# Reordering around the last attention pair in a vision-tower kernel: second LayerNorm of two tiles earlier, two out projections later

## The chip, the cores and the metric

The kernel runs on one core of one Trainium2 chip. The metric is device time in microseconds of one execution, given as the median of the runs. Times inside the kernel are read from one profiled execution, in microseconds from the start of its span. TensorE is written PE where a row names it (PEld is its weight load), VectorE is DVE, ScalarE is ACT, GpSimd is POOL, and SPq is the queue from which SyncE starts DMAs.

## The reference, cut to what matters

Sixteen images give 576 tokens of width 256. They pass a transformer layer and then a mixture of eight experts:

```
h  = patches @ W
n1 = layernorm(h; g1, b1);  q, k, v = n1 @ Wqkv + bqkv;  q, k = rope(q), rope(k)
p  = softmax(causal(q k^T / 4))          # per image (36 tokens) and head (16 heads of width 16)
x2 = h + (p v) @ Wo + bo
n2 = layernorm(x2; g2, b2)
a  = x2 + gelu(n2 @ W1 + b1) @ W2 + b2   # MLP of width 1024
h  = layernorm(h + a)
h  = layernorm(h + gate * expert(h))     # each token to one of 8 experts
```

## The kernel before, in words

Everything is fp32 unless said. The 576 tokens are five tiles (0 to 4) of 128, 128, 128, 128 and 64 rows. Attention goes by eight pairs of images (0 to 7), 72 tokens each. Every engine runs its own hand-written list of instructions in the order in which it stands; semaphores tie the lists together. Nothing reorders them, so where a step stands in its engine's list decides when it can run.

Attention, per pair p:
- PE `scores(p)` (L595, L602), DVE `soft_in(p)` (maximum L965, difference L966), ACT `exps(p)` (L1214), PE `turn_probs(p)` (transposes, L617), ACT `copy_pT(p)` (L1221), PE `values(p)` (products with V L633, row sums L638; its semaphore is `av_mm`), DVE `soft_out(p)`: the quotient, a reciprocal (L973) and a product (L974) written to `oT`, which is the buffer `nT`; semaphore `oT_ready`.
- After the last pair's `values`, SyncE (L419 to L421) starts the loads of seven of the eight experts' weights, 2 MB each. The eighth is started (L425) after the whole up pass and after GpSimd's `hx_ready` has counted five.

Out projection and second LayerNorm, per tile i:
- PE `out_proj(i)` (L652): four fp32 matmul instructions of 256 columns into bank i, once the quotients of all pairs that the tile touches are there: 2, 4, 6, 8 and 8 pairs for tiles 0 to 4. Its semaphore is `wo_mm`.
- DVE `add_x2(i)`: waits for `wo_mm`, adds the residual (L981, `x2_ready`), then statistics (L885, L886).
- DVE `normalise(1, x2, lo, hi)`: one chain of nine small dependent instructions for all tiles lo to hi-1 together (L345 to L352), then one instruction for each tile (L895, `nrm_ready[1]`).
- PE `transpose_tile(1, i)` (L501), ACT `affine_T(1, i)` (L1182, scale and bias on the way from PSUM into `nT`, `nT_ready[1]`).

MLP:
- The up pass on PE has 16 blocks q (L690), each of four matmul instructions: q = 0 to 7 for tokens 0 to 255 (tiles 0 and 1), q = 8 to 15 for the other 320. Block q writes bank q % 4 and waits for `x2_ready` q + 1 when q < 4. The transposes of tiles 2, 3 and 4 stand in front of blocks 4, 5 and 6 and need that tile's `nrm_ready[1]`. ACT applies Gelu to each block (L1241).
- The down pass follows (L709), then the third LayerNorm (L1013 and after), router, gather and experts (L800, L819).
- While the up pass runs, DVE converts expert biases (L1001 to L1004), and GpSimd, once all five tiles are normalised, adds two terms to each tile of the residual (L1348, L1349, `hx_ready`), which L1013 reads.

The order on the two engines around the change is this, on PE:

```
values(PAIRS - 2)
turn_probs(PAIRS - 1)
out_proj(0)
values(PAIRS - 1)
for i in range(1, NT):
    out_proj(i)
```

and on DVE: quotient of pair 6, `add_x2(0)`, quotient of pair 7, `add_x2(1)`, `normalise` for tiles 0 and 1, `add_x2(2)` to `add_x2(4)`, `normalise` for tiles 2 to 4, biases.

Of the kernel before, what the change touches and what calls it, by code (L numbers as in the profile page):

```python
# [37 lines left out]
NT = len(TILES)  # L38
# [4 lines left out]
PAIRS = IMGS // 2  # L43
# [83 lines left out]
def tower(nc, xT_d, tokw_d, wqkv_d, wo_d, w1_d, w2_d, we_d, wr_d, rows_d, cols_d, eb_d, const_d, out_d):  # L127
    ctx = ExitStack()
    with ctx:
# [3 lines left out]
        def sem(name):  # L133
            return ctx.enter_context(nc.semaphore(name))
# [4 lines left out]
        def cst(name):  # L139
            return const[:, lay[name][0]:lay[name][1]]  # L140
# [13 lines left out]
        def carve(n):  # L154
            at[0] += n
            assert at[0] <= (E - RES) * EXP_W
            return early[:, at[0] - n:at[0]]
# [24 lines left out]
        x2 = carve(NT * D).rearrange("p (i c) -> p i c", i=NT)  # L182
# [104 lines left out]
        pT_ready = sem("pT_ready")  # L287
        av_mm = sem("av_mm")
        oT_ready = sem("oT_ready")
# [47 lines left out]
        def inverse_root(eng, link, vh, y, a, b, var):  # L337
            def square_times(out):
                if y.shape[1] == 1:
                    link(eng.scalar_tensor_tensor(out=out, in0=y, scalar=y, in1=vh, op0=ALU.mult, op1=ALU.mult))  # L340
                else:
                    link(eng.tensor_tensor(a, y, y, ALU.mult))
                    link(eng.tensor_tensor(out, a, vh, ALU.mult))

            link(eng.tensor_scalar(vh, var, EPS, -0.5 / 3.375 ** 2, ALU.add, ALU.mult))  # L345
            link(eng.tensor_scalar(y.bitcast(I32), vh.bitcast(I32), -0.5, float(0x5F3759DF - 0x40400000),
                                   ALU.mult, ALU.add))
            square_times(b)
            link(eng.scalar_tensor_tensor(out=a, in0=b, scalar=5.0 / 3.0, in1=b, op0=ALU.add, op1=ALU.mult))
            link(eng.scalar_tensor_tensor(out=y, in0=a, scalar=1.25, in1=y, op0=ALU.add, op1=ALU.mult))  # L350
            square_times(b)
            link(eng.scalar_tensor_tensor(out=y, in0=b, scalar=2.0 / 3.0, in1=y, op0=ALU.add, op1=ALU.mult))  # L352
# [139 lines left out]
        def _(pe):  # L492
            def transpose_tile(l, i):

                t0, n = TILES[i]
                b = bank[(1 if l == 2 else 5) + i % 2]
                pe.wait_ge(nrm_ready[l], i + 1)
                if i >= 2:
                    pe.wait_ge(nT_ready[l], i - 1)
                for k in range(KT):  # L500
                    last = pe.transpose(b[:, k * P:k * P + n], nrm[l][0:n, i, k * P:(k + 1) * P], ident[0:n, 0:n])  # L501
                last.then_inc(nT_mm[l], 1)
# [105 lines left out]
            def turn_probs(p):  # L608
                pe.wait_ge(prob_ready, p + 1)
                if p >= 1:  # L610
                    pe.wait_ge(pT_ready, p)
                else:
                    pe.wait_ge(nT_ready[0], NT)
                    pe.wait_ge(qT_ready, NT)
                    pe.wait_ge(km_ready, NT)
                for g in range(HP):
                    last = pe.transpose(bank45[0:HG * SEQ, g * P:(g + 1) * P],  # L617
                                        prob[:, p % 2, g * HG * SEQ:(g + 1) * HG * SEQ], ident)
                last.then_inc(pT_mm, 1)

            def values(p):
                b = bank[6 + p % 2]
                pe.wait_ge(pT_ready, p + 1)
                pe.wait_ge(vb_ready, p + 1)
                if p == 0:
                    pe.wait_ge(vt_ready, NT)
                if p >= 2:
                    pe.wait_ge(oT_ready, p - 1)
                same = cst("vmask")[0:HG * SEQ, 0:VW]
                for t in range(KT):  # L630
                    for im in range(2):
                        for g in range(4):
                            pe.matmul(b[g * VW:(g + 1) * VW, t * PW + im * SEQ:t * PW + (im + 1) * SEQ],  # L633
                                      vb[0:HG * SEQ, 2 * p + im, 4 * t + g, :],
                                      pT[0:HG * SEQ, p % 2, 4 * t + g, im * SEQ:(im + 1) * SEQ],
                                      start=True, stop=True)
                    for g in range(4):
                        last = pe.matmul(b[g * VW:(g + 1) * VW, (KT + t) * PW:(KT + t + 1) * PW], same,  # L638
                                         pT[0:HG * SEQ, p % 2, 4 * t + g, :], start=True, stop=True)
                last.then_inc(av_mm, 1)  # L640

            def out_proj(i):

                t0, n = TILES[i]
                if i == 0:
                    pe.wait_ge(mlp_in, 64)
                    pe.wait_ge(dif_ready, PAIRS)
                if i == 3:
                    pe.wait_ge(pT_ready, PAIRS)
                pe.wait_ge(oT_ready, -(-(t0 + n) // (2 * SEQ)))  # L650
                for k in range(KT):
                    last = pe.matmul(bank[i][0:n, 0:D], oT[:, k, t0:t0 + n], wo[:, k, :],  # L652
                                     start=(k == 0), stop=(k == KT - 1))
                last.then_inc(wo_mm, 1)
# [13 lines left out]
            values(PAIRS - 2)  # L668
            turn_probs(PAIRS - 1)
            out_proj(0)  # L670
            values(PAIRS - 1)
            for i in range(1, NT):
                out_proj(i)
            pe.wait_ge(oT_ready, PAIRS)
            transpose_tile(1, 0)
            transpose_tile(1, 1)

            for s, (h0, h1) in enumerate(PARTS):
                pe.wait_ge(nT_ready[1], -(-h1 // P))
                for j in range(FT):  # L680
                    q = s * FT + j

                    if q < 4:
                        pe.wait_ge(x2_ready, q + 1)
                    if FT - 1 - LATE <= q < FT - 1:
                        transpose_tile(1, NT - FT + 1 + q)
                    if q >= 4:
                        pe.wait_ge(hid_ready, q - 3)
                    for k in range(KT):
                        last = pe.matmul(bank[q % 4][:, 0:h1 - h0], w1[:, k, j * P:(j + 1) * P],  # L690
                                         nT[:, k, h0:h1], start=(k == 0), stop=(k == KT - 1))
                    last.then_inc(up_mm, 1)
# [175 lines left out]
        def _(v):  # L868
# [13 lines left out]
            def stats(src, i):  # L882
                n = TILES[i][1]
                seen[0] += 1
                link(v.bn_stats(bst[0:n, i, :], src[0:n, i, :]))  # L885
                v.bn_aggr(mv[0:n, i, :], bst[0:n, i, :]).then_inc(stat_ready, 1)  # L886

            def normalise(l, src, lo, hi):

                v.wait_ge(stat_ready, seen[0])  # L890
                vh, y, a, b = (nw[:, j, lo:hi] for j in range(4))
                inverse_root(v, link, vh, y, a, b, mv[:, lo:hi, 1])
                for i in range(lo, hi):
                    n = TILES[i][1]
                    v.tensor_scalar(nrm[l][0:n, i, 0:D], src[0:n, i, :], mv[0:n, i, 0:1], nw[0:n, 1, i:i + 1],  # L895
                                    ALU.subtract, ALU.mult).then_inc(nrm_ready[l], 1)
# [73 lines left out]
            def soft_out(p):  # L970
                v.wait_ge(av_mm, p + 1)
                b = bank[6 + p % 2]
                link(v.reciprocal(rinv[:, p % 2, :], b[:, KT * PW:2 * KT * PW]))  # L973
                v.tensor_tensor(oT[:, :, p * PW:(p + 1) * PW], b[:, 0:KT * PW].rearrange("p (t n) -> p t n", t=KT),  # L974
                                rinv[:, p % 2, :].rearrange("p (t n) -> p t n", t=KT), ALU.mult).then_inc(oT_ready, 1)

            def add_x2(i):
                n = TILES[i][1]
                v.wait_ge(wo_mm, i + 1)
                v.wait_ge(mid_ready, i + 1)  # L980
                v.tensor_tensor(x2[0:n, i, :], bank[i][0:n, 0:D], mid[0:n, i, :], ALU.add).then_inc(x2_ready, 1)  # L981
                v.wait_ge(x2_ready, i + 1)
                stats(x2, i)
# [3 lines left out]
            for p in range(1, PAIRS + 2):  # L987
                if p < PAIRS:
                    soft_in(p)
                if p == PAIRS + 1:  # L990
                    add_x2(0)
                if p >= 2:
                    soft_out(p - 2)
            add_x2(1)
            normalise(1, x2, 0, 2)
            for i in range(2, NT):
                add_x2(i)
            normalise(1, x2, 2, NT)
# [425 lines left out]
```

## Time and profile before

| what | us |
|---|---|
| median of 3 runs | 178.02 |
| lowest, highest | 177.59, 179.08 |
| the profiled execution's own time | 178.72 |
| its span, first to last instruction | 176.8 |
| PE busy in the span | 150.6 (85%) |
| DVE busy | 114.1 (65%) |
| ACT busy | 56.3 (32%) |
| POOL busy | 55.6 (31%) |
| mean granted TensorE clock | 0.979 |

The profiled execution took 1.92 us beyond its span, and 0.70 us more than the median of the runs. A busy engine in the table is not one at its peak; which engine sets the end must be read stage by stage. A matmul's record of about 0.38 us overlaps that of the next, which begins some 0.22 us later.

### The profile page before, as it was taken

How to read it: one execution, taken by the hardware profiler on the slowest of the kernel's cores; microseconds unless marked ns; L12 is line 12 of the kernel's file. 1: busy time of each engine (PE TensorE's matmuls, PEld its weight loads, DVE VectorE, ACT ScalarE, POOL GpSimd, SP SyncE). 2: the span in 40 equal slices, each digit the busy share in tenths (PEclk: the TensorE clock that was granted, in tenths of full speed). 3: DMA queues.
4: the chain of work that ended last, by engine and by line, in shares of the span. 5: the costliest groups of instructions: out<-in, count | busy, mean ns of one | idle time of the engine just before them, and what ended most of it. 6: DMA issues, size and time to landing. Idle time of an engine off the chain costs nothing.

```text
span 176.8 us, 4749 instructions
## 1 busy us (share of the span) xinstructions
PE 150.6 (85%) x1918; PEld 103.6 (59%) x1918; DVE 114.1 (65%) x342; ACT 56.3 (32%) x127; POOL 55.6 (31%) x59
## 2 busy tenths in 40 slices
PE   0999999757888896899999998699999999999800
PEld 0778465235666673687788866465665556555600
DVE  0008899989599998897024886982919273554750
ACT  2001534337554511784500015375304040311000
POOL 1011049988099700089600000033340120202012
PEclk9999999999999999999999999999999999999965
DMA  5999702403500129999999980406999999994000
GB/s 167 337 406 413 300 33 66 125 0 76 110 4 6 32 56 378 419 441 441 422 422 437 430 343 19 134 0 195 365 376 406 411 421 417 422 423 194 4 27 15
DMA packets 9291, 42.85 MB, mean 242 GB/s; under 512 B 1478, under 2 KB 4553, under 8 KB 6194
## 3 DMA queue, kind: packets, MB, share of 16 engines
q1 hardware_dynamic: 8690, 41.13, 59.6%
q0 software_dynamic: 576, 1.38, 2.4%
q8 instruction: 17, 0.28, 0.6%
q14 instruction: 8, 0.07, 0.1%
HBM read 40.73 MB, written 1.97 MB: 241 GB/s over the span
## 4 chain that ended last, share of the span: by engine, by line
PE 53%; DVE 30%; issue 5%; DMA 4%; ACT 4%; ACTq 1%; POOL 1%; SPq 0%; POOLq 0%; DVEq 0%
PE bank L800 12%; PE bank L819 10%; PE bank L690 9%; PE bank L709 8%; PE bank L509 7%; DVE scr L925 4%; DVE rinv L973 3%; DVE expert_w L966 3%; DVE mx L965 3%; DMA out<-res,eti 2%; DVE bst L885 2%; DMA expert_w<-tokw_in 2%; PE bank L742 1%; DVE expert_w L934 1%; PE bank L617 1%
## 5 line engine op out<-in xcount | busy, mean ns | idle before, releaser
L819 PE MATMUL bank<-expert_w,scr 128*32 128x256 f32 x384 | 21.9, 379 | 0.0
L800 PE MATMUL bank<-expert_w,scr 128*32 128x256 f32 x352 | 20.1, 380 | 0.1
L1354 POOL DMA_INDIRECT scr<-token_rows,tidi x6 | 6.6, 1095 | 37.7 <-DVE tidi L1078 36.8
L509 PE MATMUL bank<-expert_w 128*128 128x256 f32 (+1 forms) x60 | 14.9, 435 | 4.0 <-DMA expert_w<-tokw_in 4.0
L1258 ACT ACTIVATE scr<-bank 128x256 f32<-128x256 f32 x24 | 9.0, 384 | 27.9 <-PE bank L800 26.1
L690 PE MATMUL bank<-nT,expert_w 128*128 128x256 f32 (+1 forms) x64 | 16.4, 409 | 1.3 <-ACT nT L1182 1.3
L1370 POOL DMA_INDIRECT out<-res,eti x6 | 5.9, 991 | 36.4 <-DVE res L1144 32.4
L819 PEld LDWEIGHTS bank<-expert_w,scr 128*32 128x32 f32 x384 | 12.6, 110 | 7.3
L709 PE MATMUL bank<-w,scr 128*128 128x256 f32 (+1 forms) x80 | 15.9, 380 | 0.0
L509 PEld LDWEIGHTS bank<-expert_w 128*128 128x128 f32 (+1 forms) x60 | 11.4, 209 | 6.9 <-DMA expert_w<-tokw_in 4.0
L800 PEld LDWEIGHTS bank<-expert_w,scr 128*32 128x32 f32 x352 | 10.6, 110 | 7.8 <-ACT scr L1274 0.3
L690 PEld LDWEIGHTS bank<-nT,expert_w 128*128 128x128 f32 x64 | 11.8, 190 | 4.7 <-ACT nT L1182 1.6
L709 PEld LDWEIGHTS bank<-w,scr 128*128 128x128 f32 (+1 forms) x80 | 13.2, 179 | 2.2
L1133 DVE SCALAR_TENSOR_TENSOR res<-bank,scr 128x256 f32<-128x256 f32 x6 | 2.9, 484 | 16.7 <-PE bank L819 16.7
L1182 ACT ACTIVATE nT<-bank,cols 128x128 f32<-128x128 f32 (+1 forms) x20 | 7.7, 444 | 12.9 <-PE bank L501 12.9
L1332 POOL TENSOR_TENSOR expert_w<-expert_w,const 72x512 f32<-72x512 f32 x8 | 9.9, 1270 | 4.8 <-DMA expert_w<-v_scratch 4.8
L617 PE MATMUL bank<-const,expert_w 128*72 128x128 f32 x64 | 8.5, 276 | 3.0 <-ACT expert_w L1214 2.2
L1317 POOL TENSOR_TENSOR scr<-scr,const 128x512 f32<-128x512 f32 (+1 forms) x5 | 7.7, 1540 | 10.7 <-DVE scr L905 10.6
L885 DVE BATCH_NORM_STATS2 bst<-res 128x6 f32<-128x256 f32 (+1 forms) x5 | 2.1, 423 | 12.5 <-ACT res L1173 12.5
L1348 POOL TENSOR_TENSOR res<-res,expert_w 128x256 f32<-128x256 f32 (+1 forms) x5 | 5.3, 1059 | 15.1 <-DVE pay L895 15.1
L1241 ACT ACTIVATE scr<-bank,cols 128x256 f32<-128x256 f32 (+1 forms) x16 | 8.0, 501 | 6.2 <-PE bank L690 6.2
L1013 DVE TENSOR_TENSOR mid<-bank,res 128x256 f32<-128x256 f32 (+1 forms) x5 | 2.1, 420 | 11.7 <-PE bank L709 11.7
(165 smaller groups left out, 286.0 us busy)
## 6 DMA issues: line engine op xcount, KB each, us to landing
expert_w<-we_in SPq DMA_DIRECT2D x8, 2048.0 KB, 21.3
expert_w<-we_in SPq DMA_DIRECT2D x14, 1024.0 KB, 10.7
expert_w<-xT_in SPq DMA_DIRECT2D x6, 288.0 KB, 4.0
expert_w<-w_in SPq DMA_DIRECT2D x1, 1024.0 KB, 10.3
w<-w_in SPq DMA_DIRECT2D x1, 1024.0 KB, 11.6
expert_w<-tokw_in SPq DMA_DIRECT2D x6, 128.0 KB, 4.3
expert_w<-wqkv_in SPq DMA_DIRECT2D x1, 768.0 KB, 8.2
const<-consts_in SPq DMA_DIRECT2D x1, 765.0 KB, 5.8
```

The costliest lines, as they stand in the source:

```text
L509: last = pe.matmul(bank[i][at:at + n, 0:D], xT[:, k, t0:t0 + n], tokw[:, k, :], start=(k < step), stop=(k >= PATCH_K - step))
L617: last = pe.transpose(bank45[0:HG * SEQ, g * P:(g + 1) * P], prob[:, p % 2, g * HG * SEQ:(g + 1) * HG * SEQ], ident)
L690: last = pe.matmul(bank[q % 4][:, 0:h1 - h0], w1[:, k, j * P:(j + 1) * P], nT[:, k, h0:h1], start=(k == 0), stop=(k == KT - 1))
L709: last = pe.matmul(bank[(4 + i) % 8][at:at + n, 0:D], hidT[:, j, t0:t0 + n], w2[:, j, :], start=(j < step), stop=(j >= FT - step))
L800: last = pe.matmul(bank[s][g * SL:(g + 1) * SL, 0:FG], xeT[:, r % 2, k, s * SL:(s + 1) * SL], w1_of(e, g, k) if r < RF else spare_w1_of(e, ...
L819: last = pe.matmul(y[s * SL:(s + 1) * SL, 0:D], ehT[:, r % 2, s, j * SL:(j + 1) * SL], w2_of(place(r, s), j) if r < RF else spare_w2_of(pl ...
L925: last = v.tensor_tensor(s4[:, :, a, :], q4[:, :, 1 - a, :], sn[:, :, a, :].broadcast_to((n, 2 * H, HD // 2)), ALU.mult)
L1182: last = a.activation(nT[:, k, t0:t0 + n], bank[5 + i % 2][:, k * P:k * P + n], ACT.Identity, scale=cols[:, g * KT + k:g * KT + k + 1], bi ...
L1241: a.activation(hidT[:, j, h0:h1], bank[q % 4][:, 0:h1 - h0], ACT.Gelu, bias=cols[:, 4 * KT + j:4 * KT + j + 1]).then_inc(hid_ready, 1)
L1258: a.activation(eh[:, s, :], bank[s][:, 0:FG], ACT.Gelu).then_inc(eh_ready[s], 1)
L1317: g.tensor_tensor(ropec[0:n, i % 2, :].rearrange("p (h c) -> p h c", c=HD), qk[0:n, i % 2, :].rearrange("p (h c) -> p h c", c=HD), cs, ALU ...
L1332: g.tensor_tensor(vb[0:R, 2 * p:2 * p + 2, :, :].rearrange("p i g c -> p i (g c)"), vrep[0:R, 2 * p:2 * p + 2, :], vm, ALU.mult)\
```

## The change

On PE, `out_proj(1)` moves in front of the last pair's `values`; `out_proj(2)` stays behind it; `out_proj(3)` and `out_proj(4)` move behind the first block of the up pass. What the projections waited for on behalf of the transposes is waited for in their place (seven quotients, and the last pair's copy out of the banks that the transposes write). On DVE, `add_x2(1)` and the `normalise` of tiles 0 and 1 move in front of the quotient of pair 7.

```diff
@@ block.tensor
             turn_probs(PAIRS - 1)
             out_proj(0)
+            out_proj(1)
             values(PAIRS - 1)
-            for i in range(1, NT):
-                out_proj(i)
-            pe.wait_ge(oT_ready, PAIRS)
+            out_proj(2)
+            pe.wait_ge(oT_ready, PAIRS - 1)
+            pe.wait_ge(pT_ready, PAIRS)
             transpose_tile(1, 0)
             transpose_tile(1, 1)
@@ up pass, in front of block q
+                    if q == 1:
+                        out_proj(NT - 2)
+                        out_proj(NT - 1)
                     if q < 4:
                         pe.wait_ge(x2_ready, q + 1)
@@ block.vector
                 if p == PAIRS + 1:
                     add_x2(0)
+                    add_x2(1)
+                    normalise(1, x2, 0, 2)
                 if p >= 2:
                     soft_out(p - 2)
-            add_x2(1)
-            normalise(1, x2, 0, 2)
             for i in range(2, NT):
                 add_x2(i)
             normalise(1, x2, 2, NT)
```

## Rows read from the trace of the kernel before

**Rows 1.** The page's 40 slices, granted TensorE clock in tenths of full speed

```profile
PEclk9999999999999999999999999999999999999965
```

**Rows 2.** The chain that ended last: start, length, engine and line

```profile
62.91 0.88 PE bank L652 x4
63.81 0.44 DVE expert_w L981
...
66.11 0.42 DVE expert_w L981
...
69.03 0.42 DVE pay L895
69.58 0.42 PE bank L501 x2
70.03 1.51 ACT nT L1182 x4
71.59 3.72 PE bank L690 x16
...
88.28 13.83 PE bank L709 x64
102.13 0.44 DVE mid L1013
```

**Rows 3.** Timeline, 63 to 70 us: start, length, engine, line, count, idle before

```profile
63.70 0.22 PEld L633 LDWEIGHTS bank<-scr,expert_w 72*32 72x32 f32 x16 [0.33 <-ACT scr L1221]
...
64.35 4.10 PE L652 MATMUL bank<-wo,nT 128*128 128x256 f32 x16
64.48 5.21 SPq L421 DMA_DIRECT2D expert_w<-we_in  x7
...
64.83 1.02 DVE L973 RECIPROCAL rinv<-bank 128x144 f32<-128x144 f32 x1
...
69.68 0.42 DVE L981 TENSOR_TENSOR expert_w<-bank,mid 128x256 f32<-128x256 f32 x1
```

**Rows 4.** Timeline, first and last matmuls of single blocks of four

```profile
63.18 0.59 PE L652 MATMUL bank<-wo,nT 128*128 128x256 f32 x2
...
74.28 1.03 PE L690 MATMUL bank<-nT,expert_w 128*128 128x256 f32 x4
```

**Rows 5.** Timeline, 71 to 76 us: normalise of tiles 2 to 4

```profile
71.69 0.40 DVE L981 TENSOR_TENSOR expert_w<-bank,mid 64x256 f32<-64x256 f32 x1
...
72.78 0.17 DVE L345 TENSOR_SCALAR nw<-mv 128x3 f32<-128x3 f32 x1
...
74.57 1.05 DVE L895 TENSOR_SCALAR pay<-expert_w,mv,nw 128x256 f32<-128x256 f32 x3
...
75.14 0.38 PE L501 MATMUL bank<-const,pay 128*128 128x128 f32 x2
```

**Rows 6.** Timeline: residual sums on GpSimd, their reader, ScalarE's first expert weights

```profile
75.71 1.24 POOL L1348 TENSOR_TENSOR res<-res,expert_w 128x256 f32<-128x256 f32 x1 [15.07 <-DVE pay L895]
...
86.40 0.72 POOL L1349 TENSOR_TENSOR res<-res,rows 64x256 f32<-64x256 f32 x1
...
91.77 0.42 DVE L1013 TENSOR_TENSOR mid<-bank,res 128x256 f32<-128x256 f32 x1 [9.00 <-PE bank L709]
...
116.03 1.91 ACT L1269 ACTIVATE w<-expert_w 128x2048 f32 x1 [3.73 <-issue]
```

**Rows 7.** Stretches: length, busy PE, PEld, DVE, ACT, POOL, granted clock, DMA

```profile
68.46:69.58 1.12, 0.00 (x0) 0.03 (x1) 1.01 (x5) 0.00 (x0) 0.00 (x0) 1.00 0.97 410
70.25:71.59 1.34, 0.01 (x2) 0.01 (x1) 1.24 (x5) 1.32 (x5) 0.00 (x0) 1.00 1.04 440
...
106.00:108.00 2.00, 2.00 (x17) 1.72 (x15) 1.72 (x9) 0.77 (x2) 0.00 (x0) 1.00 0.08 33
...
167.00:167.50 0.50, 0.37 (x6) 0.00 (x0) 0.01 (x1) 0.00 (x0) 0.00 (x0) 1.00 0.00 0
...
169.50:170.00 0.50, 0.00 (x0) 0.00 (x0) 0.41 (x3) 0.00 (x0) 0.00 (x0) 0.50 0.19 62
```

## The prediction
> **What bounds the kernel now.** I read the slices of the page first, then the chain that ended last, then the timeline of 60 to 78 us engine by engine. The slices show TensorE granted its full clock up to the last two of 40 [rows 1], so a matmul of the trace has one price everywhere that matters here. The chain shows who owns the stretch that is edited [rows 2]: the first out projection on PE (62.91), then DVE without a break from 63.81 to 69.45 (residual sum and statistics of tile 0, the quotient of pair 7, tile 1, the small chain, the normalised tile), then two transposes, ACT's four scalings (70.03, 1.51 us) and from 71.59 PE alone: 3.72 us for the first four blocks of the up pass, and on through the up and down passes until DVE takes over at 102.13. So there are two regimes with a border at 71.59. Ahead of it DVE and ACT set the pace and PE has holes: 1.12 us ahead of the transposes and 1.34 us ahead of the up pass, with PE at 0.00 and 0.01 [rows 7]. Behind it each microsecond given to PE is a microsecond of the end.
>
> **The change part by part.** I put the new lists of PE and DVE on one time axis.
>
> *a) The quotient of pair 7 leaves the chain in front of tile 1.* DVE began it at 64.83 [rows 3] and came to tile 1's residual sum at 66.11 [rows 2]: 1.28 us, reciprocal, product and hand-over. After the change tile 1's sum can start at 64.83, if its projection is done. That projection now follows the first at once on PE. The first one's last two matmuls began at 63.18 and ended at 63.77 (63.18 + 0.59) [rows 4]; a block of four costs 0.88 us in a row of such blocks [rows 2], so the second ends at 63.77 + 0.88 = 64.65, before 64.83. DVE does not wait, and everything up to the up pass comes 1.28 us earlier: the first normalised tile 67.75 instead of 69.03, transposes 68.30, ACT 68.75, first up block 71.59 - 1.28 = 70.31. Term: -1.28.
>
> *b) `values` of the last pair is pushed back on PE.* It waited for ACT's copy until 63.70 (0.33 us idle there) [rows 3]; now the second projection fills that hole and ends some 0.7 us behind it. Queued behind are `out_proj(2)` and the transposes, which DVE holds until 68.30 anyway. `values` also starts the experts' loads: the issue at 64.48 [rows 3] slips to about 65.2 and the last of them lies in a later slot by part e. The DMA share is down to 0.08 in 106 to 108 us, and ACT first reads expert weights at 116.03 [rows 7, 6], so some 8 us of cover stand over a slip of under 2. Cost 0. If that cover were gone it would cost its 0.7.
>
> *c) The quotient of pair 7 behind tile 1's normalised output.* DVE's work from 63.81 to tile 2's sum is the same, in another order, and without a wait either way, so tile 2's sum stays at 69.68 [rows 3], and the quotient ends just ahead of it. Its readers are projections 3 and 4, which in part d start later than that. Cost 0.
>
> *d) Projections 3 and 4 in the up pass.* Before, they were done by 68.45 (64.35 + 4.10 [rows 3]), in PE's slack. Now they stand behind block 0, in PE's own regime. Up blocks start (74.28 - 71.59) / 3 = 0.90 us apart [rows 2, 4]. So block 0 starts at 70.31, projection 3 at 71.21, projection 4 at 72.09, block 1 at 72.97, blocks 2 and 3 at 73.87 and 74.77, and PE is ready for the transposes of tile 2 at 75.66. Term for PE alone: +2 x 0.88 = +1.76; with a) that makes +0.5.
>
> *e) The LayerNorm of tiles 2 to 4 now waits for d.* It is one chain for three tiles, so the last projection's tile gates all of them. Before, DVE ran tiles 2, 3 and 4 at a pitch of (71.69 - 69.68) / 2 = 1.01 us with no wait [rows 3, 5]. Now tile 3's sum needs projection 3: start 71.21, plus 1.03 us from the first matmul's start to the last one's end (a block's row [rows 4]), plus 0.04 to DVE (63.77 to 63.81 [rows 4, 2]) = 72.28. DVE would have been there at 70.69: it idles 1.59 us. Tile 4's sum at 73.29 (its projection ends at 72.09 + 1.03 = 73.12, just ahead). From there by the old intervals [rows 5]: 1.09 to the chain (72.78 - 71.69), 1.79 to the normalised output (74.57 - 72.78), 0.57 to the transposes (75.14 - 74.57): 73.29 + 3.45 = 76.74. PE was ready at 75.66, so it stands still for 1.08 us. What is queued behind that wait is block 4 and all the rest of the up pass, which nobody can overtake. Before, this point was 75.14 and PE came to it with no hole. Term: +1.08.
>
> Sum: -1.28 + 1.76 + 1.08 = +1.56, which is 76.74 against 75.14 up to rounding. From the transposes of tile 2 on, PE has the same list as before, with the same waits on ACT, so the shift stays; ACT may be 0.1 to 0.2 us less late, as its Gelu of block 3 is now finished when the transposes are. GpSimd's sums shift with the normalised tiles: 75.71 becomes 77.3, the last ends at 86.40 + 0.72 + 1.6 = 88.7, and their first reader on DVE is at 91.77 [rows 6], itself 1.6 later, so they cost nothing, and the eighth expert's load is still released by PE's end of the up pass (88.28 [rows 2], now 89.9). DVE's bias work slides by the same amount into time in which it waited 9.00 us for the down pass [rows 6].
>
> The parts that the trace before does not show are two: DVE's new wait for projection 3, and the transposes' wait. Below, if the chain of DVE turned out shorter or PE reached it without the wait, +0.5 is left. Above, if block 0 itself were late by its Gelu table or by a wait of mine that is missed, 0.5 more. I take the worked value, since each of its steps has a row for the same instruction.
>
> The sum is made against the profiled execution: 178.72 + 1.56 = 180.3 (span 178.4). That execution lies 0.70 above the median of the runs, so the median of the changed kernel is 178.02 + 1.56 = **179.6**, 0.9% more. A difference of 1% (1.8 us) is about what a measurement of this kernel tells from no change, so the forecast stands just inside "same".
>
> **A rule weighed against the trace.** In the row at the end, PE works until 167.37 (0.37 of the first half microsecond) and its clock is 0.50, the 1.2 GHz level, by 169.50 [rows 7]; 2.1 us without work were enough there. The holes of 1.12 and 1.34 us, with the transposes between them, left the clock at 1.00 [rows 7]. After the change the first hole runs from the end of projection 2 to 68.30. I place that end by the work in front: 64.65 for projection 1, 0.65 us of `values` (63.70 to 64.35 [rows 3]), 0.88 us: 66.2. So the hole is 2.1 us, followed by the transposes and again 1.3 us. That is as long as the one that ended in the half clock.
> The Trainium skill, page "TensorE: Matmul & The Clock Gate", section "HAM oscillation — how this bites in real kernels", speaks against this change: gaps between bursts of matmuls can throw TensorE back to half its clock, and the next burst then starts cold. By that rule the up pass would start at 1.2 GHz. The trace agrees at 169.5, and shows no fall in the smaller holes before.
>
> **The rivals.**
> 1. *The clock falls in the longer hole.* Each block that runs at half clock takes 0.88 to 0.90 us more. Blocks 0, projections 3 and 4, blocks 1 to 3 are six, so the bounds are 0 and +5.3; no stretch of this trace has matmuls at the half clock. I take two blocks, +1.8, an estimate by which the clock stays low about as long as the hole that lowered it (two blocks at half clock last 3.6 us, the two holes are 3.4). PE and DVE lose it alike, since projection 3 gates DVE. Time 179.6 + 1.8 = 181.4. For it: the 2.1 us ahead of 169.5. Against it: the transposes break the hole, and holes of 1.1 and 1.3 us left no mark.
> 2. *Faster: the two projections cost nothing where they are put.* The mechanism: PE in the first four blocks is held up by something else, so that eight more matmuls slide in, and DVE's wait ends early enough. Then only a) is left: 178.02 - 1.28 = 176.7. It decides from the point where PE has 1.76 us of holes between block 0 and the transposes of tile 2. The row against it is 3.72 us for 16 matmuls, no idle, and the next transposes starting at 75.14, inside that record [rows 2, 5].
>    The Trainium skill, same page, section "Step-by-step: what each phase is for", says that PE pulls only weight loads ahead and keeps matmuls in program order; by that rule a projection cannot move into the hole that lies before it, and the +1.76 stands. No row here shows an order other than the program's.
> 3. *No wait at tile 2's transposes*, because DVE is less late than I have it: +0.5, 178.5.
> 4. *The delay is swallowed downstream*, by a stage that waits for GpSimd's sums or the loads rather than for PE: +0, 178.0. Against it: the chain runs through PE from 71.59 to 102.13 with no other engine that holds it [rows 2].
>
> **How the numbers follow.** Forecast 0.60, clock 0.22, faster 0.05, no wait 0.06, swallowed 0.07. Around the forecast I allow for 0.3 us of my own error and some 0.6 us between medians; a third of its chance then falls above 179.8, the 1% line. Slower by over 1%: 0.22 + 0.60 x 0.35 = 0.43, with little more from the rest, 0.44. Faster by over 1% needs rival 2 or a lucky median: 0.05 (its 176.7 is 0.7% off, so half of that would even read as no change; the other half is chance). Within 1%: 0.51. The range takes in rivals 3 and 1 and leaves most of rival 2 and part of rival 4 out: 178.2 to 181.6.
>
> **What would show the steps.** Right: tile 1's sum on DVE near 64.8, the first up block near 70.3, projection 3 near 71.2, DVE idle 1.6 us ahead of tile 3's sum (waiting for PE L652), PE idle about 1.1 us ahead of tile 2's transposes (waiting for DVE L895) near 76.7, down pass from about 89.8, experts' loads done by 108. Wrong: a granted clock under 1.00 between 66 and 76 (rival 1); the transposes of tile 2 near 75.7 with no hole (rival 3); or the shift of 1.6 at 76.7 gone by the third LayerNorm (rival 4).

## The result and the profile after

The changed kernel takes 180.91 us in the median of six runs (179.79 to 182.12), the kernel before 178.55 (177.59 to 179.89). The ratio is 1.0188, 95% interval 1.0150 to 1.0227: slower by 1.9%, where the forecast was 0.9%. By the medians it is 2.4 us, by the ratio 3.4: ratios leave out the runs that are counted as slow, medians do not. The profiled execution took 181.80 us with a span of 179.9. The granted clock differs from run to run in both kernels, and with it the time.

The page's slices of the changed kernel, the granted clock in tenths of full speed; [rows 1] answer to them:

```profile
PEclk9999999999999997899999999999999999999995
```

There is a dent in the 16th and 17th slice, 67 to 76 us, right where the change is. The stretches around it (length, busy PE, PEld, DVE, ACT, POOL, granted clock, DMA share, GB/s), for [rows 7]:

```profile
66.13:68.06 1.93, 0.00 (x0) 0.03 (x1) 1.68 (x9) 0.00 (x0) 0.00 (x0) 1.00 1.00 297
68.73:70.07 1.34, 0.01 (x1) 0.00 (x1) 1.27 (x4) 1.32 (x5) 0.00 (x0) 1.00 1.01 428
...
70.00:70.50 0.50, 0.43 (x1) 0.43 (x2) 0.47 (x2) 0.48 (x2) 0.00 (x0) 0.62 0.92 393
70.50:71.00 0.50, 0.50 (x2) 0.39 (x2) 0.06 (x1) 0.50 (x1) 0.00 (x0) 0.50 0.99 426
...
73.00:73.50 0.50, 0.50 (x2) 0.11 (x1) 0.00 (x0) 0.00 (x0) 0.00 (x0) 0.50 0.84 360
73.50:74.00 0.50, 0.50 (x3) 0.24 (x3) 0.21 (x1) 0.00 (x0) 0.00 (x0) 0.96 1.07 459
```

PE had nothing to do for 1.93 us, then 0.67 us of transposes, then nothing for 1.34 us. At 70.1 us, as block 0 started (70.07), the clock went to its 1.2 GHz level (0.50 in the rows) and stayed there until 73.5. The chain that ended last shows what that cost, and the forecast's two other terms beside it ([rows 2]):

```profile
62.69 0.88 PE bank L652 x4
63.59 0.43 DVE expert_w L985
...
64.61 0.42 DVE expert_w L985
...
68.06 0.42 PE bank L501 x2
68.51 1.51 ACT nT L1186 x4
70.07 2.06 PE bank L694 x4
72.13 2.65 PE bank L652 x8
74.81 0.42 DVE expert_w L985
...
78.16 0.44 PE bank L501 x2
...
91.35 13.83 PE bank L713 x64
```

Read against [rows 2, 5], counted from the first residual sum: the transposes of tile 0 begin 68.06 - 63.59 = 4.47 us after it, before it was 5.77, so the head gained 1.30 (forecast 1.28). Block 0, four matmul instructions, holds the chain for 2.06 us; before, four such blocks together took 3.72. The projections of tiles 3 and 4 are now links of the chain, and DVE's LayerNorm of tiles 2 to 4 hangs on them. The transposes of tile 2 begin 14.57 us after the first sum; before, 75.14 - 63.81 = 11.33.

As a yardstick for all kernels below I take the stretch from the start of the first out projection to the start of the down pass in the chain. It was 88.28 - 62.91 = 25.37 us [rows 2] and is 91.35 - 62.69 = 28.66, 3.29 more. What follows the down pass's start is as long as before in these two executions: 176.8 - 88.28 = 88.52 and 179.9 - 91.35 = 88.55. So their whole difference lies in the stretch that was edited. In the other profiles below in which the clock did not fall behind the down pass's start this rest is 87.3 to 88.7 us, and 90.4 in the last kernel's, so small effects are read better by the yardstick than by the time.

Two of the waits of 60 to 80 us (who waited, for whom: us in all, times, the longest one):

```profile
DVE expert_w L985 <- PE bank L652: 3.2, 1, 3.2
PE bank L501 <- DVE pay L899: 2.6, 2, 1.9
```

DVE waits 3.2 us for projection 3 where the forecast had 1.6; PE waits for DVE ahead of both sets of transposes.

### The profile page after: what moved, and what is told of

Read it like the earlier page. It is cut to its first block, busy times and chain, and to the rows that moved or that the text cites. A ratio compares the mean times of both kernels' runs of the same rounds, so it can differ in the third digit from the quotient of the medians.

```text
span 179.9 us, 4749 instructions
## 1 busy us (share of the span) xinstructions
PE 152.7 (85%) x1918; PEld 105.0 (58%) x1918; DVE 114.2 (63%) x342; ACT 56.5 (31%) x127; POOL 55.5 (31%) x59
## 4 chain that ended last, share of the span: by engine, by line
PE 53%; DVE 31%; issue 5%; DMA 4%; ACT 4%; ACTq 1%; POOL 1%; SPq 0%; POOLq 0%; DVEq 0%
PE bank L804 12%; PE bank L823 10%; PE bank L694 8%; PE bank L713 8%; PE bank L509 7%; DVE scr L929 4%; DVE expert_w L970 3%; DVE mx L969 3%; DVE rinv L977 3%; DMA out<-res,eti 2%; PE bank L652 2%; DVE bst L889 2%; DMA expert_w<-tokw_in 2%; PE bank L746 1%; DVE expert_w L938 1%
## 5 line engine op out<-in xcount | busy, mean ns | idle before, releaser
L694 PE MATMUL bank<-nT,expert_w 128*128 128x256 f32 (+1 forms) x64 | 17.6, 427 | 1.3 <-ACT nT L1186 1.3
L977 DVE RECIPROCAL rinv<-bank 128x144 f32<-128x144 f32 x8 | 8.4, 1047 | 1.8 <-PE bank L638 1.8
```

## The experiments

Ratios are to the kernel before, timed on the same chip in the same series, with 95% intervals. Where an edit is shown, the text says against which kernel. Mean clocks of runs take in the idle end of the kernel: the profiled execution of before has 0.979 without a dent [rows 1], so they tell roughly, and a profile exactly, whether the clock fell on the way. Four kernels came first.

**The changed kernel again.** No edit.

> The changed kernel itself, beside the others. Clock theory (the hole of 1.9 us ahead of the transposes lowers TensorE's clock, and blocks 0 and projections 3 and 4 run at 1.2 GHz): again a stretch at 0.50 that begins near 70 us, about 3 us over the kernel before (1.017). If the fall is a matter of one run, a run without it stands 1.6 us over (1.009).

1.0224 (1.0177 to 1.0272), yardstick 91.60 - 62.99 = 28.61. In its profile the clock is low from about 70.7 to 74.1:

```profile
66.00:70.00 4.00, 1.10 (x6) 0.42 (x5) 3.63 (x14) 1.19 (x4) 0.00 (x0) 1.00 0.94 319
70.00:71.00 1.00, 0.63 (x2) 0.59 (x3) 0.79 (x3) 0.98 (x2) 0.00 (x0) 0.86 0.92 393
71.00:74.00 3.00, 3.00 (x8) 1.92 (x7) 0.12 (x1) 1.09 (x2) 0.00 (x0) 0.50 1.00 426
74.00:75.00 1.00, 1.00 (x5) 0.40 (x4) 0.91 (x3) 0.00 (x0) 0.00 (x0) 0.94 1.03 442
```

The fall is in both profiles of this kernel, and by the mean clocks it is not a matter of one run: none of the twelve runs of this kernel, with the six above, has a mean clock over 0.982, while ten of the eleven runs of the kernel before in this series have 0.983 to 0.992.

**Filler matmuls in the first hole.** `fill(n)` issues n fp32 matmuls of 256 columns (two instructions each) on constants into a free bank, and nobody reads them. The edit is against the changed kernel.

```diff
             out_proj(2)
+            fill(4)
             pe.wait_ge(oT_ready, PAIRS - 1)
```

> Changed kernel with four idle-time matmuls behind projection 2. Clock theory: granted clock 1.00 from 60 to 90 us, tile 2's transposes 1.5 us earlier than in the changed kernel (near 76.7), DVE's wait for projection 3 is 1.6 us and PE's for the transposes 1.1 us, and the time is 1.6 us over the kernel before (1.009). Rival (the longer first blocks come from the order of the queue or from code loading, the clock only shows it): block 0 still takes 2 us and the time stays 3 us over (1.017).

The timeline of this kernel, from the first residual sum to tile 2's transposes (L658 is the filler, L699 the up pass):

```profile
63.12 0.42 DVE L990 TENSOR_TENSOR expert_w<-bank,mid 128x256 f32<-128x256 f32 x1
...
65.49 1.89 PE L658 MATMUL bank<-const 128*128 128x256 f32 x8
...
69.00 0.41 DVE L990 TENSOR_TENSOR expert_w<-bank,mid 128x256 f32<-128x256 f32 x1
...
69.60 1.13 PE L699 MATMUL bank<-nT,expert_w 128*128 128x256 f32 x4 [1.33 <-ACT nT L1191]
...
71.63 0.43 DVE L990 TENSOR_TENSOR expert_w<-bank,mid 128x256 f32<-128x256 f32 x1 [1.54 <-PE bank L652]
...
72.53 2.86 PE L699 MATMUL bank<-nT,expert_w 128*128 128x256 f32 x12
...
76.00 0.44 PE L501 MATMUL bank<-const,pay 128*128 128x128 f32 x2 [0.62 <-DVE pay L904]
```

With the clock at 1.00 here, block 0 takes 1.13 us (1.03 is the record of a block in the kernel before [rows 4]), DVE waits 1.54 us, and the transposes of tile 2 begin 76.00 - 63.12 = 12.88 us after the first sum, 1.55 more than before. The yardstick is 89.19 - 62.22 = 26.97, which is +1.60: the queue's order costs 1.60 and the clock 28.66 - 26.97 = 1.69. That much of the clock theory is shown, and the rival (order or code loading makes block 0 long) has fallen: nothing was changed but four matmuls in the hole. The time did not follow: 1.0259 (1.0210 to 1.0309), no better than without the filler. The windows show where it went (columns as above):

```profile
116.00:117.00 1.00, 0.83 (x9) 0.55 (x7) 1.00 (x4) 0.05 (x1) 0.00 (x0) 1.00 0.00 0
117.00:118.00 1.00, 0.92 (x8) 0.89 (x9) 0.58 (x4) 1.00 (x1) 0.00 (x0) 0.53 0.00 0
118.00:123.00 5.00, 4.97 (x37) 2.98 (x40) 1.94 (x7) 3.57 (x6) 2.57 (x2) 0.50 0.18 53
123.00:124.00 1.00, 1.00 (x16) 0.46 (x12) 0.00 (x0) 0.00 (x0) 0.00 (x0) 0.56 0.00 0
```

The clock now fell in the router stage instead, for 6.8 us, and the rest of the kernel behind the down pass's start took 180.8 - 89.19 = 91.6 us, 3.1 more than before. My expected 1.009 was wrong because I had looked at one hole only.

**Later transposes.** Against the changed kernel; `FT` is 8 and `LATE` is 3.

```diff
-                    if FT - 1 - LATE <= q < FT - 1:
-                        transpose_tile(1, NT - FT + 1 + q)
+                    if FT - LATE <= q < FT:
+                        transpose_tile(1, NT - FT + q)
```

(and the same condition and tile for ACT's `affine_T`.)

> Changed kernel with the transposes of tiles 2 to 4 ahead of blocks 5, 6 and 7. The clock falls as before. If PE's wait ahead of tile 2's transposes is on the path, it goes (0.6 to 1.0 us), and the time is 2.1 to 2.4 us over the kernel before (1.012 to 1.014). If what is late is ACT or the clock alone, it stays 3 us over.

1.0171 (1.0111 to 1.0231), which is 3.0 us with an interval of 2.0 to 4.1: against the kernel before, the time alone can't tell the two expectations apart. The yardstick can: 89.88 - 62.22 = 27.66, 1.00 less than the changed kernel, so the wait was on the path. Not all of the 1.00 is the wait, though. In this profile the clock fell near 69.1 us, 0.6 us ahead of block 0 (first a window, columns as above, then a row of the timeline):

```profile
69.00:70.00 1.00, 0.38 (x1) 0.39 (x2) 0.93 (x4) 0.98 (x3) 0.00 (x0) 0.53 0.92 393
69.62 2.08 PE L694 MATMUL bank<-nT,expert_w 128*128 128x256 f32 x4 [1.34 <-ACT nT L1186]
```

It was low for 3.4 us, as in the changed kernel, but 0.6 us of that lay in a hole, where PE had nothing to lose, so the clock cost some 0.3 us less (an estimate: half of 0.6). The next kernel gives the wait by itself.

**Filler and later transposes together.**

> Both: fill matmuls and later transposes. My three terms say that only -1.28 and +1.76 are left, 0.5 us over the kernel before (1.003), clock 1.00 throughout, no PE wait ahead of the transposes. If the two moved projections cost nothing where they stand, it is 1.3 us under (0.993).

1.0107 (1.0047 to 1.0168), yardstick 88.20 - 61.96 = 26.24, +0.87. Against the filler alone, later transposes save 0.73, not 1.08. The rows of the filled kernel say why: projection 4 to block 1 took longer than my 0.88 us (block 1 begins 72.53 - 63.12 = 9.41 us after the first sum, by my reckoning 72.97 - 63.81 = 9.16), so PE reached the transposes 0.25 us later and waited that much less. (0.73, with the 0.3 of clock, is also the 1.00 of the kernel above.) The time is above the expected 1.003, and in its profile the clock fell in the router stage again (116.3 to 123.1); of its six runs three have mean clocks of 0.966 to 0.973 and three of 0.986 to 0.988, so here the fall came in some only. The moved projections are not free: nothing near 0.993 was seen.

Three kernels took the change apart.

**Projections 3 and 4 moved alone**, DVE's order as before; the edit is against the kernel before.

```diff
-            for i in range(1, NT):
+            for i in range(1, 3):
                 out_proj(i)
             pe.wait_ge(oT_ready, PAIRS)
+            pe.wait_ge(pT_ready, PAIRS)
...
+                    if q == 1:
+                        out_proj(NT - 2)
+                        out_proj(NT - 1)
```

> Kernel before with only projections 3 and 4 moved behind block 0; DVE's order is the old one. PE's hole from projection 2 to the transposes is then 3.3 us. Clock theory: the clock falls, no head gain of 1.28, so 1.28 us slower than the changed kernel: 4.3 us over the kernel before (1.024). If the clock holds: 1.76 + 1.1 = 2.9 us over (1.016).

Median of four runs 184.50 (181.75 to 186.46) against 178.02, ratio of medians 1.036, without an interval; yardstick 92.61 - 61.98 = 30.63, +5.26. The hole ahead of the transposes is the longest of all:

```profile
68.65 1.09 PE L501 MATMUL bank<-const,pay 128*128 128x128 f32 x4 [3.24 <-DVE pay L899]
...
70.91 2.07 PE L694 MATMUL bank<-nT,expert_w 128*128 128x256 f32 x4 [1.17 <-ACT nT L1186]
```

The clock was low from 68.5 to 75.3, twice as long as in the changed kernel, so even the transposes (1.09 us for four, 0.67 elsewhere) and both projections ran slow. The direction is as the clock theory had it; the size, 4.3, was too small by 1.0 by the yardstick and by 2.2 by the medians, since I had assumed a low stretch of the same length.

**The rest of the change alone**: DVE's new order and projection 1 early, projections 3 and 4 between the transposes and block 0; the edit is against the changed kernel.

```diff
             transpose_tile(1, 0)
             transpose_tile(1, 1)
+            out_proj(NT - 2)
+            out_proj(NT - 1)
...
-                    if q == 1:
-                        out_proj(NT - 2)
-                        out_proj(NT - 1)
```

> DVE's new order and projection 1 early, but projections 3 and 4 between the transposes of tiles 0 and 1 and block 0 (they wait for the last quotient, near 69.6). Without a fall of the clock: block 0 near 71.4 as before, no wait at tile 2's transposes, within 0.3 us of the kernel before. If the first hole of 1.9 us alone brings the clock down, the fall comes near 70 again and costs 1.5 us or so (1.008). If it takes what follows the transposes too, there is no fall here.

The profiled run held its clock, with holes of 1.95 and 0.96 us, and the yardstick is 89.08 - 63.33 = 25.75, +0.38, a little over the 0.3 expected. The chain says why the early LayerNorm wins nothing by itself: the projections wait for the postponed quotient (L977), block 0 waits for the projections, and the gain is given back.

```profile
69.90 0.32 DVE nT L977
...
70.35 2.11 PE bank L652 x8
72.46 3.65 PE bank L693 x16
```

The other three runs have mean clocks of 0.977, 0.969 and 0.956 (180.3 to 182.3 us, the profiled one 178.3 at 0.992), and the ratio is 1.0160 (1.0076 to 1.0244), twice the 1.008 written down for a fall. They left no trace of where the clock fell.

**A longer hole and nothing else**, against the kernel before.

```diff
             add_x2(1)
+            for _ in range(5):
+                link(v.tensor_tensor(nw[:, 2, 0:2], nw[:, 3, 0:2], nw[:, 3, 0:2], ALU.mult))
             normalise(1, x2, 0, 2)
```

> Kernel before with five more dependent small DVE instructions (1.0 us) ahead of the first normalise, so PE's hole ahead of the transposes is 2.1 us instead of 1.1 and nothing else is moved. Clock theory: the clock falls at the start of the up pass, time 1.0 + 1.5 = 2.5 us over (1.014). Rival (the hole's length does not matter by itself): 1.0 us over (1.006), clock 1.00.

1.0073 (1.0016 to 1.0130), median 179.85 against 178.02. Undecided in the one profile, telling in the runs. In the profile the hole was 1.96 us, the clock stayed at 1.00, and the yardstick grew by 0.83 (88.88 - 62.68 = 26.20). Of the ten runs five have mean clocks of 0.982 to 0.989 and take 178.1 to 179.6 us, five have 0.964 to 0.971 and take 180.1 to 181.9. Of the thirteen runs of the kernel before in this series none is at or under 0.971; three have 0.973 to 0.977. So, by the mean clocks, a hole of 2 us, with the transposes and 1.3 us more behind it, brings the clock down in some executions and not in others; that it falls at this hole is inferred, since no low run left a trace. Neither expectation was right: I had written of the fall as certain or absent.

Three kernels tested the router stage's part: two more filler matmuls ahead of the gather, in each of them. `keep_busy` is the filler that this stage has already.

```diff
             last.then_inc(rank_mm, 1)
-            keep_busy(3)
+            keep_busy(5)
```

**Changed kernel with both fillers**, `fill(4)` and this one.

> The filled kernel of the first series fell to half clock at 117.06 us, in the router stage, for 6.8 us, instead of at 70. Here two more filler matmuls (0.9 us) also stand in the router stage's hole ahead of the gather. If that hole is what lets the clock fall there: clock 1.00 until the tail, first out projection to down pass 27.0 us as in e1, and the time 1.6 us over the kernel before (1.009). Rival: the fall in the router stage has another cause, or moves on to a third place, and the time stays at 1.02 or more.

1.0130 (1.0094 to 1.0167). The clock is 1.00 in the up pass and in the router stage, and the yardstick is 89.60 - 62.62 = 26.98. All twelve runs have mean clocks of 0.980 to 0.990; with the first filler alone all six had 0.965 to 0.972. The first line is the hole ahead of the gather with the first filler alone, 1.02 us, of which this kernel has 0.16 left; the other two are windows of this kernel:

```profile
114.84 1.70 PE L785 MATMUL bank<-scr,pay 128*128 128x128 f32 x10 [1.02 <-DVE scr L1071]
...
66.00:74.00 8.00, 6.46 (x30) 4.49 (x29) 5.94 (x21) 3.26 (x6) 0.00 (x0) 1.00 1.01 393
112.00:125.00 13.00, 12.12 (x147) 8.36 (x150) 8.59 (x37) 7.50 (x13) 3.06 (x3) 1.00 0.36 109
```

The rival (a third place, or 1.02 and more) has fallen. The ratio's lower end, 1.7 us, lies 0.1 above the yardstick's 1.6; by the medians of all runs (179.72 and 178.29) it is 1.4. What the ratio's middle has over the yardstick (0.7 us) I can't place.

**The same with later transposes.**

> The same two fillers with the later transposes. By the parts measured so far the first out projection to the down pass takes 26.2 us, 0.9 over the kernel before, and the whole is 1.005 if the clock holds; without the fillers' help 1.01 as e3.

1.0057 (1.0021 to 1.0093), yardstick 88.17 - 61.93 = 26.24, clocks 0.982 to 0.989 in all twelve runs. This is what the change costs at best: 1.0 us by the ratio, 0.87 by the yardstick, 0.8 by the medians.

**The kernel before with the router stage's filler.**

> The kernel before with the router stage's filler alone, as a control. If the filler costs nothing and the kernel before falls there only in some runs, it is 0.995 to 1.000, and its mean clocks are all 0.98 or more. If it costs its own time (it holds up the gather), 1.003.

1.0001 (0.9957 to 1.0046): no cost of the filler is seen. But four of its twelve runs have clocks of 0.961 to 0.975 and take 180.5 to 182.8 us: by them the kernel before loses its clock in some runs, too, and with the router stage's hole filled it still does, so that hole isn't the only place.

Two last kernels put fillers into the kernel before, to see whether that beats both: the first `fill(2)` below and the router stage's filler in one, the second `fill(2)` as well in the other.

```diff
                 out_proj(i)
+            fill(2)
             pe.wait_ge(oT_ready, PAIRS)
             transpose_tile(1, 0)
             transpose_tile(1, 1)
+            fill(2)
```

> The kernel before with two filler matmuls behind its last out projection, in the 1.12 us hole, and the router stage's filler. If the kernel before loses its clock in some runs in the same place as the changed kernel does in all, then its slowest runs go: no mean clock under 0.98, median 177.3 to 177.8, 0.995 to 1.000. If its low runs come from another place, they stay (some of the runs at 0.975 and 180 us).

> As e11, with two more filler matmuls between the transposes and block 0, in the 1.34 us hole. If the first hole's filler already holds the clock, nothing changes against e11. If the filler delays block 0 (it ends 0.3 us ahead of it by the rows of the kernel before), it is up to 0.2 us slower.

1.0032 (1.0006 to 1.0059) and 1.0022 (0.9989 to 1.0054); yardsticks 87.64 - 62.27 = 25.37 and 88.65 - 63.28 = 25.37, exactly as without fillers. Runs with a clock under 0.979 are one of twelve and one of thirteen, where the kernel before has five of 23, so the fillers may thin them out, but the counts are small, and the medians (178.32 and 178.09) gain nothing and miss the 177.3 to 177.8 expected. The second `fill(2)`, which left 0.47 us of hole ahead of block 0, did no harm. No version here beats the kernel before.

The profiled execution of the last kernel took 180.84 us, 2.8 more than its median and 3.0 more than that of the kernel ahead of it (177.88), with a granted clock of 1.00 from 60 to 173 us. Of the 3.0 us, 1.0 came ahead of the first out projection (63.28 against 62.27), and 1.7 among the experts' matmuls, partly here, where the other has 64 matmuls without a hole (chain: start, length, line):

```profile
164.84 1.49 PE bank L825 x18
166.33 0.86 issue
167.19 2.81 PE bank L825 x45
```

So a run can be long without a fall of the clock, and a long time alone does not show one.

## Why the prediction was off

The range (178.2 to 181.6) held the time because it took rival 1 in. The forecast, 179.6 and "within 1%" likeliest, took the wrong case: rival 1 is what happened, and it had a chance of 0.22.

- *a) Head gain, -1.28.* Measured -1.30. Right.
- *b) Experts' loads.* The issue moved from 64.48 [rows 3] to 65.13, and what follows the down pass's start is as long as before (88.55 and 88.52). Right, cost 0.
- *c) The quotient behind tile 1's output.* With full clock tile 2's sum is at 69.00 - 63.12 = 5.88 us after the first (filled kernel), before 69.68 - 63.81 = 5.87. Right.
- *d) and e) Projections on the path and the LayerNorm behind them, +1.76 and +1.08.* The sum was right: +1.55 at tile 2's transposes and +1.60 on the yardstick in the filled kernel, against a forecast of +1.56. Its split was off by a quarter of a microsecond: block 1 starts 72.53 - 69.60 = 2.93 us after block 0, 2.03 more than the 0.90 between blocks before, and PE waited 0.82 (the row's 0.62 counts from the end of a record, which overlaps the next start by 0.16).
- *The clock*, taken as held in the forecast. This is the step that failed: the sum put the clock at nothing, and it cost 1.69 us. I had the new hole at 2.1 us (it was 1.93), had the row in which a pause of 2.1 us was followed by the half clock [rows 7], and had priced the case at +1.8 (it was +1.69). I then discounted it because the transposes break the hole and the holes of before left the clock at 1.00. The runs showed that this cover was thin: the profile of before was one execution, and other runs of that same kernel have lower clocks, as the last two series show. The transposes (0.67 us between 1.93 and 1.34) did not save it.
- *Rival 1's size, +1.8 for two blocks.* It came near for a reason that holds, 3.4 us at half the clock with PE busy lose half of 3.4, which is 1.7, and by a rule that does not: that the clock stays low about as long as the holes before it. With holes of 3.24 and 1.17 us it stayed low for 6.8, and in the router stage for 6.8 behind a longest hole of 1.02. That the length fitted here is luck.
- *The row that stood for the rival.* The kernel's end has the same instructions in every kernel, and the fall there does not come at a fixed distance: 2.1 us behind the last matmul in the trace of before, 5.3 us in that of the changed kernel. Over all 14 profiles it is 2.1 to 5.4 us, and the one that I read was the shortest. It could not tell that a hole of 2.1 us is enough, nor did the holes of before tell that theirs are safe.
- *Rivals 2 to 4.* Nothing for them: the projections cost PE time one for one, the wait at tile 2 was there, and nothing downstream took the delay up.

The end of the changed kernel in windows (columns as above). PE is busy for the first 0.6 of the first one and never again; the clock leaves 1.00 in the last.

```profile
170.00:171.00 1.00, 0.60 (x10) 0.11 (x1) 0.32 (x2) 0.00 (x0) 0.17 (x1) 1.00 0.00 0
...
174.00:175.00 1.00, 0.00 (x0) 0.00 (x0) 0.00 (x0) 0.00 (x0) 0.00 (x0) 1.00 0.00 0
175.00:176.00 1.00, 0.00 (x0) 0.00 (x0) 0.00 (x0) 0.00 (x0) 0.12 (x1) 0.97 0.03 8
```

So the changed kernel's 3.29 us are 1.60 of order and 1.69 of clock. The Trainium skill, page "TensorE: Matmul & The Clock Gate", section "HAM oscillation — how this bites in real kernels", tells of a kernel whose bursts of matmuls are parted by waits for DMA, in which TensorE falls back to its half clock and the next burst starts cold; with a hole of 1.93 and one of 1.34 us around the transposes this trace agrees, at 70.1 us.

Open: why the first filler's kernel fell in the router stage in its profile, and by the mean clocks probably in all its six runs, while few runs of the kernel before have such clocks; the router stage's list is the same in both. The router filler's effect shows the place, not the reason for the frequency. The low runs of the kernel with the rest of the change alone and of the kernel with the longer hole are known by their mean clock only. And the changed kernel and the one with the longer hole have the same holes (1.93 and 1.34 us, 1.96 and 1.33), yet by the mean clocks the clock fell in all twelve runs of the one and in five of ten of the other: what else counts, no run here shows.

## What to carry to other kernels

Before moving matmuls out of an engine's idle time, ask what that idle time was worth: here the moved projections had been free where they stood (in PE's slack ahead of the LayerNorm), and cost 2.9 us of path where they went (2.03 on PE and 0.82 of PE's wait behind them), more than the 1.3 us that the early LayerNorm won: 1.6 net. They had also been what kept PE busy, so the hole that they left was paid a second time in the clock. Price a new hole on PE both ways, with and without a fall. One trace gives no safe length: it showed none at holes of 1.12 and 1.34 us, where other runs of the same kernel have lower mean clocks, and the pause at its end, 2.1 us before the fall, was the shortest of 14. Look at several runs' clocks before trusting one profile.

## What was not expected of the hardware

- Behind the last matmul the clock stays at 1.00 for 2.1 us in one profile (before), 5.4 in another (the rest of the change alone), with the same instructions there.
- The clock's fall comes or does not come from run to run with the same instructions: with the 1.96 us hole, five runs of ten at mean clocks up to 0.971 and five from 0.982, their middles 2.9 us apart.
- With the fall prevented in one place it came in another, where it was worse: low for 6.8 us in the router stage instead of 3.4 in the up pass, with PE busy 0.83 us of the microsecond ahead of it.
- The low stretch is not of one length: 3.4 us in the changed kernel (70.1 to 73.5), 6.8 in the router stage (117.1 to 123.9) and 6.8 behind the longest hole (68.5 to 75.3), with PE busy through most of each.
